# Inputs laid out for TensorE: ctx and feed-forward weights with the contracted dimension first, x and out by token

## The chip, the cores and the metric

The kernel runs on one core of one Trainium2 chip. The metric is the device time in microseconds (us) of one execution. The kernel before took 460.31 us, the median of three runs (459.64 to 460.33). What is done on the host with the inputs and the output is not in that time.

## The reference

One gated cross-attention block with a feed-forward block, for 32 batches of 128 tokens with 128 features, 16 heads of 64:

```python
def attention(q, k, v):                       # q = layernorm(x), k = v = ctx, per batch
    qh, kh, vh = split_heads(q @ Wq), split_heads(k @ Wk), split_heads(v @ Wv)
    dots = einsum('bhid,bhjd->bhij', qh, kh) * 64 ** -0.5
    dots = where(mask | causal, -max, dots)
    return merge_heads(softmax(dots) @ vh) @ Wo + bo
def linear(x, W, b, A, B):                    # W: (out, in), fake-quantised to 8 bits
    s = max(abs(W)) / 127
    Wq = clip(round(W / s), -128, 127) * s
    return x @ Wq.T + b + 2.0 * (x @ A.T) @ B.T
x = x + tanh(g_xattn) * attention(layernorm(x), ctx, ctx)
x = x + tanh(g_ffn) * linear(gelu(linear(layernorm(x), W_fc, ...)), W_proj, ...)
```

All is float32. W_fc is 512 x 128, W_proj 128 x 512, the A and B have rank 16.

## The kernel before, in words

The five engines run their own programs, written out by hand, and wait for one another on counted semaphores. Nothing is planned by a tool: the order in each engine's function is the order of its work.

**Slots.** The work is cut into slots, one per batch; `slot(i, c)` exists once per engine. Slots 0 and 1 stand alone, 2 to 17 are in a loop of four rounds of four slots, 18 to 32 are written out. In slot b TensorE does, in order: the scores of batch b (line 837), half of the turns of the probabilities of batch b-1 (line 849), the output projection of batch b-2 (line 879), a filler if there is one, the other half of the turns, six jobs (projections of q and k for the next pair of batches, and of the values of batch b, lines 770 to 772), in odd slots the turn of the pair after next (line 779), and the attention product of batch b-1 (line 867). TensorE waits before the scores for the values of the batch before to be copied out by VectorE (line 472).

**Turns.** A projection needs its input with the features on the partitions. x is normalised by token, then turned by TensorE with a multiplication by the identity; ctx is loaded by token, two batches at a time by SP into a double buffer C (`load_ctx`, line 174), and turned beside x. `turn` is four transposes into one bank, two of x and two of ctx. ScalarE then copies the bank, rounded to the type float32r (`turn_hi`, line 335), and VectorE subtracts this from the bank (`turn_lo`, line 465): a projection is three products of high and low parts (`split3`).

**GpSimd** normalises the probabilities (line 253): in slot b the fourth group of batch b-1, then three groups of batch b, each behind VectorE's reciprocals. In odd slots it also makes the reciprocal deviations of the pair after next (line 241) and, last in the slot, adds the gated bias to that pair's x (line 247).

**Weights of the feed-forward.** They are prepared in slots 18 to 26 by fillers. TensorE turns B (slots 18 and 19), turns the maxima (20, 21), multiplies A and B (23, 24) and turns the quantised weights W (25, 26). VectorE takes the maxima of both W (18), copies the turned B (18, 19), quantises in three passes each (21, 22), adds the product of A and B (23, 24), and makes the low part of W_fc (25) and the gated W_proj (26). VectorE's filler stands ahead of its second copy of the values in even slots.

**The start.** SP and ScalarE issue the loads. TensorE multiplies the identity with itself (`warm`, four and three times, two instructions each), with the turn of the first ctx pair between, then makes the first projections of k and q (line 935) in two steps, as the parts of the weights come in. VectorE and GpSimd make the low parts of the weights Wk, Wq and Wv. Before slot 2 VectorE waits for the rest of x and of the mask.

**The end.** After slot 31 the feed-forward runs in eight groups of four batches (lines 1017 to 1047), and SP stores each group of 512 tokens; the last in two halves.

Of the kernel before, what the change touches and what calls it, by code (L numbers as in the profile page):

```python
# [6 lines left out]
F32 = mybir.dt.float32  # L7
F32R = mybir.dt.float32r
ALU = mybir.AluOpType
# [47 lines left out]
def build(nc, x, ctx, mask, g_xattn, g_ffn, Wq, Wk, Wv, Wo, bo, W_fc, b_fc, A_fc, B_fc, W_proj,  # L57
          b_proj, A_proj, B_proj, out):
    st = ExitStack()
    with st:  # L60
# [3 lines left out]
        def sem(name):  # L64
# [3 lines left out]
        C = sb("C", [P, 2, 2 * P])  # L68
# [36 lines left out]
        Bfc = sb("Bfc", [P, CHUNKS, RANK])  # L105
        Bpr = sb("Bpr", [P, RANK])
        BT = sb("BT", [RANK, FF + P])
# [10 lines left out]
        xn2 = (xn[:, :].rearrange("p a t -> p (a t)"), C[:, :].rearrange("p a t -> p (a t)"))  # L118
# [3 lines left out]
            for n in ("A0", "A1", "A2", "A3", "T0", "T1", "O0", "O1"))  # L122
# [6 lines left out]
        (ld_wq0, ld_wq1, ld_wk0, ld_wk1, ld_x0, ld_x1, ld_x2, ld_c0, ld_c1, ld_mask0, ld_mask, ld_wv0,  # L129
         ld_wv1, ld_wo, ld_bias, ld_gate, ld_ffn, ld_lora) = (sem(n) for n in (  # L130
             "ld_wq0", "ld_wq1", "ld_wk0", "ld_wk1", "ld_x0", "ld_x1", "ld_x2", "ld_c0", "ld_c1",
# [4 lines left out]
         gbias_ready, bT_turned, bT_ready, lora_ready, wprep, wmax_turned, wm_turned, w1_hi_ready,  # L136
         w12_ready) = (sem(n) for n in (
             "ident_set", "consts_set", "w_hi", "wq_lo", "wk_lo0", "wk_lo1", "wv_hi", "wv_lo",
             "gates_ready", "wo_ready", "gbias_ready", "bT_turned", "bT_ready", "lora_ready",
             "wprep", "wmax_turned", "wm_turned", "w1_hi_ready", "w12_ready"))  # L140


        (c0_turned, c0_hi, c0_lo, qk0_dve) = (
            sem(n) for n in ("c0_turned", "c0_hi", "c0_lo", "qk0_dve"))
# [17 lines left out]
        x_v = x.rearrange("b p d -> p b d")  # L162
        c_v = ctx.rearrange("b p d -> p b d")
        out_v = out.rearrange("b p d -> p b d")
        X_b = X[:, :].rearrange("p (b d) -> p b d", d=P)
        HALF = INNER // 2
# [6 lines left out]
        def _(sp):  # L173
            def load_ctx(i, c):
                if c >= 2:
                    sp.wait_ge(turn_done, 2 * i + c - 1)
                sp.dma_start(C[:, c % 2, :].rearrange("p (b d) -> p b d", d=P),
                             c_v[:, bass.ds(4 * i + 2 * c, 2), :]).then_inc((ld_c0, ld_c1)[c % 2], 16)

            maskb_v = mask.rearrange("(a b) j -> a (b j)", a=1)  # L180
            load_ctx(0, 0)
# [5 lines left out]
            load_ctx(0, 1)  # L187
# [12 lines left out]
            sp.dma_start(Wf[:, 0, :].rearrange("p (c d) -> p c d", d=P),  # L200
                         W_fc.rearrange("(c p) d -> p c d", p=P)).then_inc(ld_ffn, 16)
# [3 lines left out]
            sp.dma_start(Bfc[:, :, :], B_fc.rearrange("(c p) r -> p c r", p=P)).then_inc(ld_lora, 16)  # L205
            sp.dma_start(Bpr[:, :], B_proj).then_inc(ld_lora, 16)
            with nc.allow_non_contiguous_dma(reason="512 biases, once"):
                sp.dma_start(bfc[:, :], b_fc.rearrange("(c p) -> p c", p=P)).then_inc(ld_lora, 16)

            with sp.Fori(0, PAIRS // 2 - 1) as i:  # L210
                load_ctx(i, 2)
                load_ctx(i, 3)

            for c in range(GROUPS - 1):
                sp.wait_ge(f_out, c + 1)
                sp.dma_start(out_v[:, 4 * c:4 * c + 4, :], X_b[:, 4 * c:4 * c + 4, :])\
                    .then_inc(stored, 16)
            for n in range(2):
                b = BATCHES - 4 + 2 * n
                sp.wait_ge(f_out, GROUPS + n)  # L220
                sp.dma_start(out_v[:, b:b + 2, :], X_b[:, b:b + 2, :]).then_inc(stored, 16)
# [4 lines left out]
        def _(pool):  # L226
# [28 lines left out]

            def slot(i, c):
# [8 lines left out]
                if ahead:  # L265
                    pair_resid(i, c // 2 + 2)

# [20 lines left out]
            wk_split()  # L288
            pair_rstd(0, 1)
# [5 lines left out]
            pair_resid(0, 1)  # L295
            slot(0, 1)
# [14 lines left out]

            for b in range(LAST + LEAD, BATCHES + 1):
# [10 lines left out]
        def _(act):  # L323
            act.dma_start(X_b[:, 0:2], x_v[:, 0:2]).then_inc(ld_x0, 16)
            act.dma_start(Wk_raw[:, HALF:], Wk[:, HALF:]).then_inc(ld_wk1, 16)
            act.dma_start(Wq_raw[:, 0:HALF], Wq[:, 0:HALF]).then_inc(ld_wq0, 16)
            act.dma_start(X_b[:, 2:6], x_v[:, 2:6]).then_inc(ld_x1, 16)
# [7 lines left out]
            def turn_hi(i, c, bank):  # L335
                act.wait_ge(turn_done, 2 * i + c + 1)
                act.activation(tT_hi[:, c % 2, :], bank[:, :], ACT.Copy).then_inc(thi_done, 1)
# [51 lines left out]
            act.wait_ge(c0_turned, 1)  # L389
            act.activation(tT_hi[:, 0, 2 * P:], T0[:, 2 * P:], ACT.Copy).then_inc(c0_hi, 1)  # L390
# [21 lines left out]
            def weight_1_hi():  # L412
                act.wait_ge(wm_turned, 1)
                act.activation(W1_hi[:, :], O1[:, :], ACT.Copy).then_inc(w1_hi_ready, 1)
# [12 lines left out]
            fillers = {25: weight_1_hi, 31: lambda: turned_hi(0), 32: lambda: turned_hi(1)}  # L427
# [10 lines left out]
        def _(dve):  # L438
# [26 lines left out]
            def turn_lo(i, c, bank):  # L465
                dve.wait_ge(thi_done, 2 * i + c + 1)
                dve.tensor_tensor(tT_lo[:, c % 2, :], bank[:, :], tT_hi[:, c % 2, :].bitcast(F32),  # L467
                                  ALU.subtract).then_inc(tlo_done, 1)
# [121 lines left out]
            pair_stats(0, 0)  # L590
            dve.wait_ge(c0_hi, 1)
# [496 lines left out]
```

## Time and profile before

| | |
|---|---|
| median of three runs | 460.31 us |
| the profiled execution | 460.25 us |
| its span, from the first to the last instruction | 458.4 us |
| TensorE's first instruction, a warm-up matmul | 1.54 us after the span's start |
| TensorE (matmul) busy | 449.3 us, 98% of the span |
| VectorE busy | 348.9 us, 76% |
| ScalarE busy | 334.9 us, 73% |
| GpSimd busy | 179.0 us, 39% |
| DMA | 10.21 MB, most of it in the first 23 us |

Engines are named PE (TensorE matmul), PEld (its weight loads), DVE (VectorE), ACT (ScalarE), POOL (GpSimd) and SP. A row of the timeline has the start, the time taken, the engine, the line, the operation, what it writes and reads with shapes, how many instructions were merged, and in brackets the idle time of the engine before it with what ended it. Matmuls are pipelined: the time of one contains that in which the next has begun already, so the distance of starts tells what one costs in a dense run. A float32 matmul is two instructions, a transpose one.

### The profile page before, as it was taken

What the parts mean: (1) busy time and instruction counts of PE and PEld (TensorE: products, weight loads), DVE (VectorE), ACT (ScalarE), POOL (GpSimd) and SP (SyncE); (2) the same over time, 40 slices, a digit from 0 to 9 for tenths busy, and PEclk for the clock granted to TensorE, in tenths of its full rate; (3) what the DMA queues carried; (4) which work ended last, traced back from release to release, by engine and by line L of the source; (5) the groups of instructions that cost most, each with busy time, mean ns of one, the idle gap of its engine ahead of it and who ended that gap; (6) DMA issues with size and microseconds to landing.
All of it is one profiled execution on the core that took longest, in us unless ns stands there. A gap on an engine that the chain in (4) does not pass through costs nothing.

```text
span 458.4 us, 13773 instructions
## 1 busy us (share of the span) xinstructions
PE 449.3 (98%) x4519; PEld 415.3 (91%) x4519; DVE 348.9 (76%) x1684; ACT 334.9 (73%) x1279; POOL 179.0 (39%) x189
## 2 busy tenths in 40 slices
PE   8889999999999999999999999999999999999997
PEld 7779999999999999999989999889999998899897
DVE  4878878787877878787888898878879879735541
ACT  3798777777777777777778887677777778645532
POOL 2464434344443344343434333344345445423420
DMA  7910000000000000000000000000000000001012
GB/s 223 277 27 13 2 14 2 11 0 11 0 11 0 11 0 11 0 11 0 12 2 13 2 9 6 1 14 1 2 1 2 2 1 3 1 1 46 27 44 69
DMA packets 14988, 10.21 MB, mean 22 GB/s; under 512 B 2177, under 2 KB 13073, under 8 KB 14945
## 3 DMA queue, kind: packets, MB, share of 16 engines
q1 hardware_dynamic: 13712, 8.48, 6.5%
q10 hardware_dynamic: 1232, 1.18, 0.8%
q8 instruction: 24, 0.39, 0.4%
q14 instruction: 20, 0.16, 0.1%
HBM read 7.56 MB, written 2.10 MB: 21 GB/s over the span
## 4 chain that ended last, share of the span: by engine, by line
PE 92%; DVE 4%; issue 1%; POOL 1%; DMA 1%; ACT 0%; SPq 0%; DVEq 0%; POOLq 0%
PE A L837 13%; PE T L849 13%; PE O L879 12%; PE O L867 12%; PE A L770 10%; PE A L772 10%; PE A L771 10%; PE T L1044 6%; PE A L779 1%; DVE v L472 1%; DVE prob L495 1%; PE A L935 1%; DMA prob<-in_L_xattn_Wk 1%; POOL prob L253 1%; PE O L1013 1%
## 5 line engine op out<-in xcount | busy, mean ns | idle before, releaser
L253 POOL TENSOR_TENSOR prob<-prob,invsum 128x512 f32<-128x512 f32 x128 | 133.4, 1046 | 222.3 <-DVE invsum L503 222.3
L347 ACT ACTIVATE prob<-prob,rowmin 128x128 f32<-128x128 f32 x512 | 198.0, 393 | 1.3 <-DVE rowmin L495 1.3
L495 DVE CUSTOM_DVE_ANT_0 prob<-A,bias 128x128 f32<-128x128 f32 x512 | 112.9, 286 | 15.3 <-PE A L837 14.4
L347 ACT ACTIVATION_READ_ACCUMULATOR prob<-prob,rowmin 128x1 f32 x512 | 98.8, 193 | 0.0
L356 ACT ACTIVATE probT<-T 128x512 f32<-128x512 f32 x64 | 37.7, 589 | 78.8 <-PE T L849 78.7
L849 PE MATMUL T<-ident,prob 128*128 128x128 f32 x512 | 68.9, 277 | 1.1 <-POOL prob L253 1.0
L837 PE MATMUL A<-qk 64*128 64x128 f32 x1024 | 65.8, 278 | 1.8 <-DVE v L472 1.1
L341 ACT ACTIVATE qk<-A 128x512 f32<-128x512 f32 x120 | 65.0, 587 | 2.6 <-PE A L772 1.9
L837 PEld LDWEIGHTS A<-qk 64*128 64x128 f32 x1024 | 59.8, 188 | 7.3 <-issue 6.3
L867 PEld LDWEIGHTS O<-probT,v 128*64 128x64 f32 x1024 | 55.2, 137 | 9.5 <-issue 8.9
L472 DVE COPY v<-A 128x512 f32<-128x512 f32 x64 | 43.8, 686 | 26.3 <-PE A L772 25.5
L867 PE MATMUL O<-probT,v 128*64 128x128 f32 x1024 | 63.2, 276 | 0.4 <-DVE tT_lo L706 0.4
L879 PE MATMUL O<-Wo_sb,headT 128*128 128x128 f32 x512 | 62.9, 275 | 0.0
L849 PEld LDWEIGHTS T<-ident,prob 128*128 128x128 f32 x512 | 56.4, 141 | 6.6 <-POOL prob L253 1.7
L879 PEld LDWEIGHTS O<-Wo_sb,headT 128*128 128x128 f32 x512 | 60.0, 192 | 0.1
L516 DVE COPY headT<-O 128x512 f32<-128x512 f32 x64 | 43.2, 687 | 5.9 <-PE O L867 5.8
L509 DVE COPY probT<-T 128x512 f32<-128x512 f32 x64 | 43.7, 683 | 3.9 <-PE T L849 3.9
L495 DVE DVE_READ_ACCUMULATOR2_ANT rowmin<- 128x1 f32 x512 | 42.4, 83 | 0.0
L424 ACT ACTIVATE v<-A,bfc 128x512 f32<-128x512 f32 x32 | 21.7, 689 | 22.3 <-PE A L772 22.1
L770 PE MATMUL A<-tT_hi,Wq_hi 128*128 128x256 f32 x120 | 36.2, 302 | 0.7 <-DVE tT_lo L467 0.7
L771 PE MATMUL A<-tT_lo,Wq_hi 128*128 128x256 f32 x120 | 33.5, 279 | 0.0
L770 PE MATMUL A<-tT_hi,Wk_hi 128*128 128x256 f32 x120 | 33.5, 279 | 0.0
(159 smaller groups left out, 741.0 us busy)
## 6 DMA issues: line engine op xcount, KB each, us to landing
C<-in_ctx SPq DMA_DIRECT2D x16, 128.0 KB, 2.1
out<-X SPq DMA_DIRECT2D x7, 256.0 KB, 2.3
Wo_sb<-in_L_xattn_Wo SPq DMA_DIRECT2D x1, 512.0 KB, 7.8
maskb<-in_mask_BxS_bf SPq DMA_DIRECT2D x1, 448.0 KB, 13.0
prob<-in_L_xattn_Wk SPq DMA_DIRECT2D x1, 256.0 KB, 4.0
prob<-in_L_xattn_Wk ACTq DMA_DIRECT2D x1, 256.0 KB, 4.1
prob<-in_L_xattn_Wq SPq DMA_DIRECT2D x1, 256.0 KB, 5.5
prob<-in_L_xattn_Wq ACTq DMA_DIRECT2D x1, 256.0 KB, 6.8
```

The costliest lines, as they stand in the source:

```text
L253: pool.tensor_tensor(pr, pr, invsum[:, c % 2, 4 * g:4 * g + 4].unsqueeze(2) .to_broadcast([P, 4, P]), ALU.mult).then_inc(prob_done, 1)
L341: act.activation(qk[:, c % 2, j], bank[:, :].rearrange("p (a t) -> p a t", a=2), ACT.Copy).then_inc(qk_out, 1)
L347: e = act.activation(prob[:, c % 2, h, :], prob[:, c % 2, h, :], ACT.Exp, bias=rowmin[:, c % 2, h:h + 1], scale=-1.0, accum_out=rowsum[:, ...
L472: dve.tensor_copy(v[:, c % 2, w // 2, 512 * (w % 2):512 * (w % 2) + 512], bank[:, :])\
L495: m = dve.tensor_tensor_reduce(prob[:, c % 2, h, :], A[g][:, n * P:n * P + P], bias[:, c % 2, :], 1.0, FMAX, ALU.add, ALU.min, rowmin[:, c ...
L770: pe.matmul(dst, w_hi, m_hi, start=True, stop=False)
L771: pe.matmul(dst, w_hi, m_lo, start=False, stop=False)
L772: return pe.matmul(dst, w_lo, m_hi, start=False, stop=True)
L837: m = pe.matmul(A[2 * (j // 4) + e][:, j % 4 * P:j % 4 * P + P], qk[rows, par, j, 0, q], qk[rows, par, j, 1, q], start=True, stop=True)
L849: t = pe.transpose(T[g % 2][:, n * P:n * P + P], prob[:, c % 2, 4 * g + n, :], ident[:, :])
L867: m = pe.matmul(O[j // 4][DH * e:DH * e + DH, j % 4 * P:j % 4 * P + P], v[:, par, r, col:col + DH], probT[:, place(j, e), :], start=True, ...
L879: m = pe.matmul(O0[:, 0:P], headT[:, j * P:j * P + P], Wo_sb[:, j, :], start=(j == 0), stop=(j == FEATS - 1))
```

## The change

The host hands over ctx as features x (batch, token), W_fc, W_proj and both B with the contracted dimension first, and x by token with all batches of a token side by side; out comes back in that form and is put in order by the host. In the kernel:

- All of ctx stays on the chip (CT). It is loaded in three pieces: pair 0, pair 1, and, ahead of Wo, the rest of x and the rest of the mask on SP's queue, the other 28 batches. `load_ctx` goes.
- A turn has the two transposes of x alone; `turn_hi` and `turn_lo` work on half the columns. The high and low parts of ctx are made by GpSimd (`ctx_split`, a copy and a subtraction of 128x256), last in its odd slots; the first pair's by VectorE at the start. The next slot's projections wait for it.
- The turns of B and of W and their copies go. The maxima are taken in slots 18 and 19, the quantisations are in 22 and 23, the products of A and B in 24 and 25, the rounding of W_fc by ScalarE in 26. GpSimd makes the low part of W_fc and the gated W_proj, at the end of its slot 26.
- The warm-up is twelve matmuls in one piece instead of four and three.

```diff
-            load_ctx(0, 0)
+            sp.dma_start(CT[:, 0:2 * P], ctx[:, 0:2 * P]).then_inc(ld_c0, 16)
...
-            load_ctx(0, 1)
+            sp.dma_start(CT[:, 2 * P:4 * P], ctx[:, 2 * P:4 * P]).then_inc(ld_c1, 16)
...
-            sp.dma_start(Wo_sb[:, :, :], Wo.rearrange("(q p) d -> p q d", p=P)).then_inc(ld_wo, 16)
-            sp.dma_start(X_b[:, 6:BATCHES], x_v[:, 6:BATCHES]).then_inc(ld_x2, 16)
+            sp.dma_start(CT[:, 4 * P:], ctx[:, 4 * P:]).then_inc(ld_c2, 16)
+            sp.dma_start(Wo_sb[:, :, :], Wo.rearrange("p (q d) -> p q d", d=P)).then_inc(ld_wo, 16)
+            sp.dma_start(X[:, 6 * P:], x[:, 6 * P:]).then_inc(ld_x2, 16)
...
-            with sp.Fori(0, PAIRS // 2 - 1) as i:
-                load_ctx(i, 2)
-                load_ctx(i, 3)
...
+            def ctx_split(i, c):
+                if c >= 2:
+                    pool.wait_ge(v_done, 4 * (2 * i + c - 1))
+                keys, of = (slice(None), c % 2, slice(2 * P, 4 * P)), bass.ds((4 * i + 2 * c) * P, 2 * P)
+                pool.tensor_copy(tT_hi[keys], CT[:, of]).then_inc(ctx_hi, 1)
+                pool.wait_ge(ctx_hi, 2 * i + c)
+                pool.sem_inc(pool_passed, 1)
+                pool.tensor_tensor(tT_lo[keys], CT[:, of], tT_hi[keys].bitcast(F32), ALU.subtract)\
+                    .then_inc(ctx_lo, 1)
...
                 if ahead:
                     pair_resid(i, c // 2 + 2)
+                    ctx_split(i, c // 2 + 2)
...
             pair_rstd(0, 0)
             wk_split()
+            pool.wait_ge(ld_c1, 16)
+            ctx_split(0, 1)
             pair_rstd(0, 1)
             wv_split(0)
             wv_split(1)
...
+                if b == 26:
+                    weight_1_lo()
+                    weight_2()
...
-                pe.wait_ge((ld_c0, ld_c1)[c % 2], 16 * (i + c // 2 + 1))
-                for n in range(4):
-                    m = pe.transpose(bank[:, n * P:n * P + P],
-                                     (xn, C)[n // 2][:, c % 2, n % 2 * P:n % 2 * P + P], ident[:, :])
+                for r in range(2):
+                    m = pe.transpose(bank[:, r * P:r * P + P], xn[:, c % 2, r * P:r * P + P], ident[:, :])
                 m.then_inc(turn_done, 1)
...
                     if which == 0:
                         pe.wait_ge(tlo_done, 2 * i + pair + 1)
+                        pe.wait_ge(ctx_lo, 2 * i + pair)
...
             pe.wait_ge(ident_set, 2)
-            warm(4)
-            pe.wait_ge(ld_c0, 16)
-            first_turn(C, T0, 2 * P).then_inc(c0_turned, 1)
-            warm(3)
+            warm(12)
             pe.wait_ge(c0_lo, 1)
             pe.wait_ge(w_hi, 1)
...
-            fillers = {18: lambda: lora_b(0), 19: lambda: lora_b(1), 20: turn_range, 21: turn_max,
-                       23: lambda: lora_ba(0), 24: lambda: lora_ba(1), 25: lambda: turn_weights(0),
-                       26: lambda: turn_weights(1), 31: lambda: turn_x(0), 32: lambda: turn_x(1)}
+            fillers = {20: turn_range, 21: turn_max, 24: lambda: lora_ba(0), 25: lambda: lora_ba(1),
+                       31: lambda: turn_x(0), 32: lambda: turn_x(1)}
```

## Rows read from the trace of the kernel before

**Rows 1.** The chain that ended last, by engine (page, part 4).

```profile
PE 92%; DVE 4%; issue 1%; POOL 1%; DMA 1%; ACT 0%; SPq 0%; DVEq 0%; POOLq 0%
```

**Rows 2.** Timeline of TensorE: the scores that open slots 16, 18, 19, 22, 23, 24, 26, 27.

```profile
202.22 2.06 PE L837 MATMUL A<-qk 64*128 64x128 f32 x32
...
226.16 2.06 PE L837 MATMUL A<-qk 64*128 64x128 f32 x32
...
238.76 2.06 PE L837 MATMUL A<-qk 64*128 64x128 f32 x32 [0.38 <-DVE v L472]
...
275.33 2.06 PE L837 MATMUL A<-qk 64*128 64x128 f32 x32
...
287.83 2.06 PE L837 MATMUL A<-qk 64*128 64x128 f32 x32 [0.71 <-DVE v L472]
...
301.23 2.06 PE L837 MATMUL A<-qk 64*128 64x128 f32 x32
...
326.75 2.06 PE L837 MATMUL A<-qk 64*128 64x128 f32 x32
...
338.89 2.06 PE L837 MATMUL A<-qk 64*128 64x128 f32 x32
```

**Rows 3.** Timeline of TensorE, a turn at the end of slot 15.

```profile
199.80 0.38 PE L779 MATMUL A<-ident,xn 128*128 128x128 f32 x2
200.01 0.38 PE L779 MATMUL A<-ident,C 128*128 128x128 f32 x2
```

**Rows 4.** Groups of TensorE by line and shape: count, busy us, mean ns, idle before.

```profile
L779 PE MATMUL A<-ident,C 128*128 128x128 f32 x28 | 5.3, 273 | 0.0
```

**Rows 5.** Groups of GpSimd by line and shape, columns as in rows 4.

```profile
L276 POOL TENSOR_TENSOR Wv_lo<-probT,Wv_hi 128x512 fp32r<-128x512 f32 x2 | 2.5, 1285 | 0.4 <-ACT Wv_hi L333 0.4
```

**Rows 6.** Timeline of GpSimd, the end of slot 27 and its next operation but one.

```profile
350.15 0.73 POOL L247 TENSOR_TENSOR X<-X,gbias 128x256 f32<-128x256 f32 x1
...
354.31 1.04 POOL L253 TENSOR_TENSOR prob<-prob,invsum 128x512 f32<-128x512 f32 x1 [2.45 <-DVE invsum L503]
```

**Rows 7.** Timeline of the start, all engines.

```profile
5.27 1.15 ACT L333 ACTIVATE Wk_hi<-prob 128x512 fp32r<-128x512 f32 x2 [0.26 <-DMA prob<-in_L_xattn_Wk]
...
6.04 0.55 PE L935 MATMUL A<-tT_hi,Wk_hi 128*128 128x256 f32 x1 [0.72 <-ACT Wk_hi L333]
...
8.97 0.42 DVE L597 TENSOR_TENSOR tT_lo<-T,tT_hi 128x256 fp32r<-128x256 f32 x1 [2.30 <-ACT tT_hi L394]
...
9.51 1.29 DVE L575 SCALAR_TENSOR_TENSOR Wq_lo<-prob,Wq_hi 128x512 fp32r<-128x512 f32 x2
...
12.96 2.53 POOL L276 TENSOR_TENSOR Wv_lo<-probT,Wv_hi 128x512 fp32r<-128x512 f32 x2 [0.39 <-ACT Wv_hi L333]
...
13.97 2.11 PE L837 MATMUL A<-qk 64*128 64x128 f32 x32
...
16.16 0.60 DVE L459 TENSOR_SCALAR xn<-X,meanvar,rstd 128x128 f32<-128x128 f32 x2
...
34.96 2.06 PE L837 MATMUL A<-qk 64*128 64x128 f32 x32
```

**Rows 8.** The chain that ended last, in order of time: start, us, what.

```profile
9.37 1.25 PE O L935 x6
...
11.32 1.36 PE A L935 x12
```

**Rows 9.** Loads of ctx: time from issue to landing.

```profile
DMA to landing us min/median/max: 2.0/2.1/8.1
```

**Rows 10.** Timeline in slot 15: VectorE's normalisation and GpSimd beside it.

```profile
195.88 1.30 DVE L459 TENSOR_SCALAR xn<-X,meanvar,rstd 128x128 f32 x2
...
196.04 1.05 POOL L253 TENSOR_TENSOR prob<-prob,invsum 128x512 f32<-128x512 f32 x1 [0.87 <-DVE invsum L503]
```

**Rows 11.** By stretches: us, engines' busy us (count), granted clock, DMA share, GB/s.

```profile
20.00:22.00 2.00, 2.00 (x17) 1.89 (x17) 1.89 (x7) 1.29 (x3) 1.44 (x2) 1.00 1.01 301
22.00:24.00 2.00, 1.31 (x17) 1.11 (x18) 0.59 (x3) 1.89 (x7) 0.64 (x1) 1.00 0.65 131
```

More of the change, by code:

```diff
@@ L204, in _ @@
             sp.dma_start(Apr[:, :], A_proj).then_inc(ld_lora, 16)
[L205 to L208, printed above, removed]
-            with sp.Fori(0, PAIRS // 2 - 1) as i:
-                load_ctx(i, 2)
-                load_ctx(i, 3)
+            sp.dma_start(BfcT[:, :], B_fc).then_inc(ld_lora, 16)
+            sp.dma_start(BprT[:, :], B_proj).then_inc(ld_lora, 16)
+            sp.dma_start(bfc[:, :], b_fc).then_inc(ld_lora, 16)
             for c in range(GROUPS - 1):
                 sp.wait_ge(f_out, c + 1)
-                sp.dma_start(out_v[:, 4 * c:4 * c + 4, :], X_b[:, 4 * c:4 * c + 4, :])\
+                sp.dma_start(out[:, 4 * c * P:(4 * c + 4) * P], X[:, 4 * c * P:(4 * c + 4) * P])\
                     .then_inc(stored, 16)
@@ L220, in _ @@
                 sp.wait_ge(f_out, GROUPS + n)
-                sp.dma_start(out_v[:, b:b + 2, :], X_b[:, b:b + 2, :]).then_inc(stored, 16)
+                sp.dma_start(out[:, b * P:(b + 2) * P], X[:, b * P:(b + 2) * P]).then_inc(stored, 16)
             sp.wait_ge(stored, 16 * (GROUPS + 1))
@@ L615, in gate_wo, with weight_range @@
                     .then_inc(wo_ready, 1)
-            def weight_range():
+            def weight_range(n):
                 dve.wait_ge(ld_ffn, 32)
-                for n in range(2):
-                    dve.tensor_reduce(wabs[:, n:n + 1], Wf[:, n, :], AX.X, ALU.max,
-                                      apply_absolute_value=True).then_inc(wprep, 1)
+                dve.tensor_reduce(wabs[:, n:n + 1], Wf[:, n, :], AX.X, ALU.max,
+                                  apply_absolute_value=True).then_inc(wprep, 1)
             def weight_max():
@@ L923, in slot, with first_turn @@
                     attend(i, c - 1, filler_read.get(4 * i + c) if filler else None)
-            def first_turn(src, bank, at):
+            def first_turn(bank):
                 for r in range(2):
-                    m = pe.transpose(bank[:, at + r * P:at + r * P + P], src[:, 0, r * P:r * P + P],
-                                     ident[:, :])
-                return m
+                    m = pe.transpose(bank[:, r * P:r * P + P], xn[:, 0, r * P:r * P + P], ident[:, :])
+                m.then_inc(turn_done, 1)
             def first_project(W_hi, W_lo, j, at, part=range(3)):
@@ L971, in _, with lora_ba @@
                     slot(i, c)
[L973 removed]
+            def lora_ba(n):
                 pe.wait_ge(ld_lora, 80)
                 if n == 0:
+                    m = pe.matmul(O1[:, :], Afc[:, :], BfcT[:, :], start=True, stop=True)
+                else:
                     for c in range(CHUNKS):
[L977 to L986 removed]
+                        m = pe.matmul(O1[:, c * P:c * P + P], Apr[:, c * P:c * P + P], BprT[:, :],
                                       start=True, stop=True)
[L988 to L989 removed]
                 m.then_inc(lora_ready, 1)
[L992 to L996 removed]
             def turn_range():
@@ L1070, with lay @@
         "L0_ffn_B_fc", "L0_ffn_W_proj", "L0_ffn_b_proj", "L0_ffn_A_proj", "L0_ffn_B_proj"]
+def lay(name, a):
+    if name == "x":
+        a = a.transpose(1, 0, 2).reshape(P, BATCHES * P)
+    elif name == "ctx_1024":
+        a = a.transpose(2, 0, 1).reshape(P, BATCHES * P)
+    elif name == "L0_xattn_Wo":
+        a = a.reshape(FEATS, P, P).transpose(1, 0, 2).reshape(P, FEATS * P)
+    elif name == "L0_ffn_W_proj":
+        a = a.T.reshape(CHUNKS, P, P).transpose(1, 0, 2).reshape(P, FF)
+    elif name == "L0_ffn_b_fc":
+        a = a.reshape(CHUNKS, P).T
+    elif name in ("L0_ffn_W_fc", "L0_ffn_B_fc", "L0_ffn_B_proj"):
+        a = a.T
+    return np.ascontiguousarray(a)
 def kernel(**inputs):
@@ L1079 @@
     for name in _INS:
-        a = np.ascontiguousarray(inputs[name])
+        a = lay(name, np.asarray(inputs[name]))
         arrays[f"in_{name}"] = a
@@ L1083 @@
                                    kind="ExternalInput").ap())
-    args.append(nc.dram_tensor("out", (BATCHES, P, P), F32, kind="ExternalOutput").ap())
+    args.append(nc.dram_tensor("out", (P, BATCHES * P), F32, kind="ExternalOutput").ap())
     build(nc, *args)
     r = run_bass_kernel_spmd(nc, [arrays], core_ids=[0])
-    return r.results[0]["out"]
+    return np.ascontiguousarray(r.results[0]["out"].reshape(P, BATCHES, P).transpose(1, 0, 2))
```

120 lines of the change are left out of this document (42 added, 78 removed).

## The prediction

> **What bounds the kernel now.** The engines' busy shares put TensorE far ahead, but they overstate it, since matmuls overlap. So I went to the chain of waits: 92% of what ended last is TensorE [rows 1]. From here I go by start-to-start times in the timeline. There the loop over batches is dense: a pair of slots, each as long as a batch, takes 202.22 to 226.16 = 23.94 us [rows 2], with no idle time on TensorE. Three stretches are not dense: the start, where every engine waits in turn; slots 18 to 26, where the feed-forward weights are prepared; and the last store. What TensorE no longer does in the loop comes off the end; what other engines do counts only where TensorE waits for it.
>
> **Part 1, the ctx turns in the loop.** Of each turn's four transposes the two of ctx go. The two of x start at 199.80, the two of ctx at 200.01 [rows 3]: a pair of transposes is worth 0.21 us. Those of ctx in the loop's slots are 28 instructions [rows 4], so 14 pairs: 14 x 0.21 = **3.0 us** saved. ScalarE's and VectorE's halves of the split shrink too, but they run beside attention and nothing waits for them.
>
> What comes in their place is GpSimd's: a 128x256 copy and a 128x256 subtraction per pair, queued behind the residual addition at the end of an odd slot. No row shows that copy. Its nearest row is GpSimd's own two-input 128x256, 0.73 us [rows 6]; as a ceiling I keep its subtraction of 128x512 into the same rounded type, 1.285 [rows 5]. It passes the columns of a copy at the least, so it cannot be free or a gain. I take 0.73 each, 1.5 us with the wait between them, and keep 2.7 as the upper end. Queued behind the split is the normalisation of the odd batch's fourth group, for which TensorE's turns of the next slot wait. In the window read the residual addition ends at 350.88 and that normalisation starts at 354.31, when VectorE's reciprocals are there [rows 6]: 3.4 us of room, less the 0.2 by which the slot shortens. Both ends fit, so the split costs nothing. The wait that the copy carries, for the projection of the values, has ended by then, as projections end before attention. TensorE's new wait for the split stands in the next slot's projections, later still. If the cover were gone, everything over 3.2 us per pair would be on the path, 14 times.
>
> **Part 2, the weights in slots 18 to 26.** From 226.16 to 338.89 nine slots take 112.73 us [rows 2]. Undisturbed, four pairs and one even slot (23.94 less the 0.43 of a turn, halved: 11.75) make 107.5, so preparation costs 5.2. Slot by slot, against 11.75 for an even and 12.19 for an odd one:
> - 18: 12.60, 0.85 too long: four transposes of B, and 0.38 us of waiting for a copy of the values, which is queued on VectorE behind two maxima and the copy of the turned B. Transposes and copy go, the second maximum moves on: 0.85 saved; 0.45 if the maximum that stays still delays it.
> - 19 to 21: 36.57 against 36.13, 0.44 too long. A transpose and a small copy leave, a maximum comes to 19, the first quantisation leaves 21: I take half of it, 0.2 saved.
> - 22: 12.50, 0.75 too long, 0.71 of it waiting for the values behind a quantisation. Another quantisation stands there now: 0 saved.
> - 23: 13.40, 1.21 too long: the first product of A and B. It moves to 24, and a quantisation comes, which in an odd slot (21) caused no wait: 1.2 saved.
> - 24 and 25: 25.52 against 23.94, 1.58 too long (one product, four transposes). Now two products, at slot 23's 1.2 each: 0.8 lost.
> - 26: 12.14, 0.39 too long, for four transposes: saved. ScalarE's rounding moves here from 25, to the same place in its queue, where TensorE waited for nothing.
>
> Together 0.85 + 0.2 + 1.2 - 0.8 + 0.4 = 1.85; I take **1.8 us**, from 1.2 to 2.4. GpSimd's two new weight passes are queued behind slot 26's last normalisation; at 1.285 each [rows 5] they take 2.6 of the 3.4 us of room found in part 1, and no ctx split stands there.
>
> **Part 3, the start.** TensorE's first projection starts at 6.04, behind ScalarE's first rounded weights, and these behind a load [rows 7]: taking the turn of ctx out of that chain gains nothing there. But what follows runs slowly. The view by stretches gives a granted clock of 1.00 throughout [rows 11], yet six equal projections take 1.25 us from 9.37, and twelve take 1.36 from 11.32 [rows 8]: 0.21 and 0.11 apart, the spacings of 1.2 and of 2.4 GHz. Ahead of 6.04 TensorE had been idle for 0.72 us. Twelve warm-up matmuls are 24 instructions; 0.21 apart they last from 1.5 to 6.6, with no gap. So the projections begin up to 0.6 late, but in the better case fast, and the 4.4 us up to 10.45 become 2.2. For the first scores (13.97 now) the ends are 0.6 late and 1.0 early; no more, because VectorE's split of Wq (9.51 to 10.80) waits for loads, and statistics and copies of q and k are queued behind it. I take 0.9 early, as an unbroken run of matmuls is what preceded the rise.
>
> Against that, GpSimd now splits the second ctx pair ahead of the Wv splits, and that pair's load takes 8.1 us from its issue near 3.2 [rows 9], to 11.3. The Wv splits go from 12.96 to 15.49 [rows 7] to about 13.4 to 16.0. VectorE normalises the second pair at 16.16 and would at 15.2, beside GpSimd. Two such VectorE operations take 0.60 us alone [rows 7], and 1.30 when one of GpSimd's starts beside them [rows 10]. So most of the gain is lost again: the normalisation ends 0.2 earlier than now, and the half-size subtraction behind it (0.42 [rows 7] for about 0.7) adds 0.3. **Start: 0.5 us** saved, from -0.6 to 1.3.
>
> The Trainium skill, page "SBUF — State Buffer", section "SBUF: two separate sides", calls this an exclusive lock: a GpSimd operation and a VectorE operation in a two-port mode, or with two SBUF inputs, shut one another out for a whole instruction. It speaks against giving GpSimd the splits. By it the start is worth the 0.5; without it 1.3, and the time would be 454.0. In the loop it changes nothing, as VectorE reads PSUM while the split runs.
>
> **Part 4, loads and stores.** 28 batches of ctx (1.8 MB) now stand on SP's queue ahead of Wo, x and the mask. The start's loads end in the stretch from 22 to 24 us; at the 301 GB/s of the stretch before [rows 11] the new load adds 6.1, which makes 30 at the latest. VectorE asks for x and the mask ahead of slot 2, just before its scores (34.96 now [rows 7], 34.5 then). Hidden, by 4 us; the same bytes per pair leave the loop, where TensorE never waited for them. The last store has rows of 1 KB instead of 512 B: **0.1 us**, between 0 and 0.3.
>
> **Sum.** The profiled execution took 460.25 us, 1.85 more than its span and 0.06 under the median of 460.31. 460.25 - 3.0 - 1.8 - 0.5 - 0.1 = 454.85, **454.8 us**.
>
> **Rivals.**
> - *The start gains in full* (453.7): longer rows bring the loads sooner, the second ctx pair is split before the Wv splits are due, and VectorE meets neither: 1.3 instead of 0.5, and 0.3 from the loads. For it: x and ctx come in rows of 1 KB and more. Against it: their place on the queues is the same.
> - *The start gives back* (455.9): the warm-up ends at 6.6 and the projections are slow all the same, -0.6 instead of 0.5. For it: the warm-up ran before, too, and the spacing halved only at 10.45.
> - *GpSimd becomes late* (slower): over 3.2 us per split, the fourth group's normalisation delays the turns in every even slot. It decides from 3.2 + 5.4/14 = 3.6 us on; with both operations at twice the dearest row (2.6 us each), 14 x 2.0 = 28 more, 483 us. Against it: at that size the row has 0.73.
> - *The first loads come late* (457): the mask lands 2 us after it is asked for, if from 11 us on the rate falls to half. Against it: the 301 GB/s.
>
> **How the numbers follow.** Forecast 0.56, full start 0.20, start gives back 0.15, late loads 0.04, late GpSimd 0.05. The range 452.4 to 457.2 takes in the bounds of start and weights together (453.4 to 456.6) and about 0.8 either way for waits that a dense loop may hide. A measurement of this kernel tells 0.2%, 0.9 us, from no change. All cases but the late GpSimd lie under 459.4, a tail of the late loads aside: faster 0.93, same 0.03, slower 0.04.
>
> **What would show it.** Right: pairs of slots near 23.7; slots 18, 23 and 26 at the undisturbed length, 24 and 25 about 1.2 over it; first scores near 13.1, with projections 0.11 apart from the first; GpSimd's split under 1.6 us and over before the next normalisation. Wrong: turns in even slots that wait for GpSimd; an engine idle behind a load ahead of slot 2; projections that begin 0.21 apart after 6.6.

## The result and the profile after

The changed kernel takes 454.45 us, the median of four runs (454.01 to 454.66), against 460.32 of the kernel before (four runs beside it, 459.64 to 461.0): a ratio of 0.9871, with a 95% interval of 0.9854 to 0.9888. The forecast of 454.8 us was 0.35 us too high. The profiled execution took 454.01 us, 1.81 more than its span of 452.2, so it is the fastest of the four.

The chain that ended last, by engine (page of the kernel after, part 4), is still TensorE's [rows 1]. The share of loads has gone from 1% to 2%; the line behind it on the page names the mask:

```profile
PE 92%; DVE 4%; DMA 2%; issue 1%; POOL 1%; SPq 0%; DVEq 0%; POOLq 0%
```

The timeline of TensorE after, the scores that open slots 16, 18, 19, 22, 23, 24, 26 and 27, the same slots as [rows 2]:

```profile
199.29 2.06 PE L829 MATMUL A<-qk 64*128 64x128 f32 x32
...
222.99 2.06 PE L829 MATMUL A<-qk 64*128 64x128 f32 x32
...
234.70 2.06 PE L829 MATMUL A<-qk 64*128 64x128 f32 x32
...
270.72 2.06 PE L829 MATMUL A<-qk 64*128 64x128 f32 x32
...
283.21 2.06 PE L829 MATMUL A<-qk 64*128 64x128 f32 x32 [0.71 <-DVE v L485]
...
295.15 2.06 PE L829 MATMUL A<-qk 64*128 64x128 f32 x32
...
321.28 2.06 PE L829 MATMUL A<-qk 64*128 64x128 f32 x32
...
332.99 2.06 PE L829 MATMUL A<-qk 64*128 64x128 f32 x32
```

A pair of slots is 222.99 - 199.29 = 23.70 us, 0.24 shorter than before. Slots 18 to 26 take 110.00 instead of 112.73. Of the two waits for the values in [rows 2], the one ahead of slot 19 is gone and the one ahead of slot 23 has stayed, 0.71 as before.

GpSimd's timeline after, at the end of slot 15 (start, us, engine, line, operation; in brackets the idle time before it):

```profile
198.75 0.40 POOL L247 CAST tT_hi<-CT 128x256 fp32r x1
199.34 0.73 POOL L250 TENSOR_TENSOR tT_lo<-CT,tT_hi 128x256 fp32r<-128x256 f32 x1 [0.19 <-POOL tT_hi L247]
202.62 1.04 POOL L239 TENSOR_TENSOR prob<-prob,invsum 128x512 f32<-128x512 f32 x1 [2.56 <-DVE invsum L516]
```

The split begins at 198.75 and ends at 200.07, 1.32 us in all. Then GpSimd is idle for 2.56 us until VectorE's reciprocals let it go on: the split is hidden. The least idle time that any of the 14 splits leaves is 0.99 us, in slot 28, then 1.16 in slot 2.

The start, VectorE's timeline after:

```profile
9.30 0.29 DVE L494 SCALAR_TENSOR_TENSOR bias<-maskb,causal 128x128 f32<-128x128 uint8 x1 [0.82 <-DMA maskb<-in_mask_BxS_bf]
9.51 1.28 DVE L588 SCALAR_TENSOR_TENSOR Wq_lo<-prob,Wq_hi 128x512 fp32r<-128x512 f32 x2
...
11.62 0.17 DVE L463 TENSOR_SCALAR meanvar<-meanvar 128x2 f32<-128x2 f32 x1
...
15.38 0.71 DVE L471 TENSOR_SCALAR xn<-X,meanvar,rstd 128x128 f32<-128x128 f32 x2
```

And TensorE's, in the same execution:

```profile
1.53 4.91 PE L932 MATMUL T<-ident 128*128 128x128 f32 x24 [1.53 <-POOL ident L217]
...
6.40 0.28 PE L925 MATMUL A<-tT_lo,Wk_hi 128*128 128x256 f32 x1
6.52 0.28 PE L925 MATMUL A<-tT_hi,Wk_hi 128*128 128x256 f32 x1
...
10.25 0.39 PE L925 MATMUL A<-tT_hi,Wq_hi 128*128 128x256 f32 x1 [0.73 <-DVE Wq_lo L588]
...
13.19 2.29 PE L829 MATMUL A<-qk 64*128 64x128 f32 x32
...
22.20 2.06 PE L829 MATMUL A<-qk 64*128 64x128 f32 x32 [0.69 <-ACT qk L355]
```

The last row is slot 1's scores. The projections of k run 0.12 apart from 6.40 on, as forecast. But TensorE then stands for 0.73 us: the split of Wq starts at 9.51, to the hundredth where it started before [rows 7]. Ahead of it in VectorE's queue is the first use of the mask, and the mask's load lands at 9.3.

Loads, two rows of the page of after (part 6: KB, us from issue to landing), and by stretches the two that answer to [rows 11]:

```profile
CT<-in_ctx SPq DMA_DIRECT2D x1, 1792.0 KB, 13.0
...
maskb<-in_mask_BxS_bf SPq DMA_DIRECT2D x1, 448.0 KB, 15.5
```

```profile
20.00:22.00 2.00, 1.51 (x12) 1.31 (x12) 1.46 (x7) 1.64 (x3) 1.40 (x2) 1.00 1.01 422
22.00:24.00 2.00, 1.80 (x32) 1.80 (x32) 0.27 (x2) 2.00 (x12) 0.03 (x1) 1.00 0.94 385
```

The mask, issued at 11.19, is there at 26.7; the scores of slot 2, for which it is wanted, start at 33.67.

### The profile page after: what moved, and what is told of

Its sections match the earlier page's. It is cut to its first block, busy times and chain, and to the rows that moved or that the text cites. A ratio compares the mean times of both kernels' runs of the same rounds, so it can differ in the third digit from the quotient of the medians.

```text
span 452.2 us, 13681 instructions
## 1 busy us (share of the span) xinstructions
PE 443.9 (98%) x4484; PEld 409.7 (91%) x4484; DVE 344.0 (76%) x1681; ACT 329.6 (73%) x1278; POOL 197.7 (44%) x221
## 2 busy tenths in 40 slices
DMA packets 4636, 10.21 MB, mean 23 GB/s; under 512 B 944, under 2 KB 2000, under 8 KB 4336
## 4 chain that ended last, share of the span: by engine, by line
PE 92%; DVE 4%; DMA 2%; issue 1%; POOL 1%; SPq 0%; DVEq 0%; POOLq 0%
PE A L829 13%; PE T L841 13%; PE O L859 13%; PE O L871 12%; PE A L763 11%; PE A L765 10%; PE A L764 10%; PE T L1016 6%; DMA maskb<-in_mask_BxS_bf 2%; DVE prob L508 1%; DVE v L485 1%; POOL prob L239 1%; PE A L771 1%; PE O L985 1%; PE A L925 0%
```

## The experiments

All medians are in us. The kernels were measured in three groups, each on one chip beside the kernel before, whose median there is given in brackets: base, turns put back, short warm-up and split between the Wv splits (459.82); the two with the mask's use moved, odd quantisations and long split (460.05); split last, weight turns and the three parts together (459.79). A difference between two groups is surer by the traces than by the medians. Line numbers are those of each experiment's own kernel; most have moved by a line or more.

**The change again, as a base.**

> The changed kernel itself, on this chip, as the mark for the three that share it: 454.4 us, with the kernel before at 460.3 (ratio 0.987). Theory: of the 6 us some 3.1 are TensorE's transposes in the loop's 14 turns, 1.85 the weight slots, 1.1 the start, so that a profile again shows first scores near 13.2 and pairs of slots at 23.66.

Measured 454.47 (454.11 to 454.97), ratio 0.9881 [0.9866, 0.9896]. This time the profile caught the slowest execution, 454.97. Loop and weights are those of the first profile; the start is not. From its timeline (VectorE and GpSimd):

```profile
9.87 0.29 DVE L494 SCALAR_TENSOR_TENSOR bias<-maskb,causal 128x128 f32<-128x128 uint8 x1 [0.81 <-DMA maskb<-in_mask_BxS_bf]
...
12.14 0.74 POOL L250 TENSOR_TENSOR tT_lo<-CT,tT_hi 128x256 fp32r<-128x256 f32 x1 [0.18 <-POOL tT_hi L247]
12.19 0.72 DVE L463 TENSOR_SCALAR meanvar<-meanvar 128x2 f32<-128x2 f32 x1
```

The mask came 0.57 later, and an operation on two columns, 0.17 us in the other execution, took 0.72: it started while GpSimd's subtraction ran and ended with it. The Trainium skill, page "SBUF — State Buffer", section "SBUF: two separate sides", says that of a VectorE operation in a two-port mode, or with two SBUF inputs, and a GpSimd operation, the one that comes second is shut out for the other's whole instruction. This row agrees, with 0.55 us for the smallest of operations; in which mode that operation ran, no row tells.

**TensorE's turns put back**, with nothing else of the change undone (the two extra transposes turn x once more into columns that nobody reads):

```diff
-                for r in range(2):
-                    m = pe.transpose(bank[:, r * P:r * P + P], xn[:, c % 2, r * P:r * P + P], ident[:, :])
+                for n in range(4):
+                    r = n % 2
+                    m = pe.transpose(bank[:, n * P:n * P + P], xn[:, c % 2, r * P:r * P + P], ident[:, :])
```

> The changed kernel with two more transposes in each turn (x turned a second time, into the half of the bank where ctx stood; nobody reads it). Theory, that the loop's gain is TensorE's own two transposes: 14 x 0.22 = 3.1 us come back, 457.5 us, pairs of slots at 23.88. Rival, that the loop's gain comes from the halved work of ScalarE and VectorE in the turn, or from the loads that left the loop: these stay as they are, so 454.4 us and pairs at 23.66.

Measured 457.28 (456.98 to 458.12), ratio 0.9944 [0.9930, 0.9957]: 2.81 more than the base. Its timeline of TensorE, a turn and the scores of slots 16 and 18:

```profile
199.55 0.60 PE L772 MATMUL A<-ident,xn 128*128 128x128 f32 x4
...
201.97 2.06 PE L830 MATMUL A<-qk 64*128 64x128 f32 x32
...
225.91 2.06 PE L830 MATMUL A<-qk 64*128 64x128 f32 x32
```

The pair is 23.94 again. The medians contain two different starts; from slot 1's scores to slot 31's the two traces take 358.57 and 355.36 us, so the 28 transposes are worth 3.21. So the loop's gain is TensorE's two transposes per turn, and not the lighter load of the other engines or of the queues.

**The warm-up short again**: `warm(7)`, as many matmuls as before, without the turn between.

```diff
-            warm(12)
+            warm(7)
```

> The changed kernel with seven warm-up matmuls in place of twelve, so that TensorE is idle for 1 us or more before its first projection. Theory, that the start's gain is the projections' speed: they begin at 6.0 to 6.2 but 0.21 us apart, Wq's projections are reached at 11 instead of 10.25, first scores near 14.0 instead of 13.2, 455.2 us. Rival, that the start's gain comes from the shorter chain of ctx and the longer rows of the loads: first scores near 13.2 and 454.4 us, or 0.1 less.

Measured 454.49 (454.25 to 454.87), ratio 0.9885 [0.9870, 0.9900]: no difference from the base. The theory, that the longer warm-up brings the start's gain, fell. The spacing of the projections did what was foreseen (the view by stretches gives a granted clock of 1.00 throughout, as before), TensorE's timeline with the short warm-up:

```profile
5.72 0.55 PE L925 MATMUL A<-tT_hi,Wk_hi 128*128 128x256 f32 x1 [0.83 <-ACT Wk_hi L347]
...
8.84 0.41 PE L925 MATMUL O<-tT_hi,Wk_hi 128*128 128x256 f32 x1
9.06 0.40 PE L925 MATMUL O<-tT_lo,Wk_hi 128*128 128x256 f32 x1
...
10.47 0.34 PE L925 MATMUL A<-tT_hi,Wq_hi 128*128 128x256 f32 x1
```

The projections of k are some 0.21 apart until 9.27 and end just as the low part of Wq is there. In the first profile, with the long warm-up, they end a microsecond sooner, and TensorE waits for it. That leaves little for the long warm-up to earn: with the short one TensorE reaches the projections of q at 10.47, and in the five profiles that share the changed kernel's start these begin at 10.25 to 10.82, so by these it is worth 0.2 us at most, less than the medians can tell.

**GpSimd's ctx split in the start moved between the two Wv splits**, so that the second of these meets VectorE's normalisation on purpose:

```diff
             wk_split()
-            pool.wait_ge(ld_c1, 16)
-            ctx_split(0, 1)
             pair_rstd(0, 1)
             wv_split(0)
+            pool.wait_ge(ld_c1, 16)
+            ctx_split(0, 1)
             wv_split(1)
```

> The changed kernel with GpSimd's split of the second ctx pair put between the two Wv splits instead of ahead of the reciprocal deviations, so that the second Wv split runs from about 14.9 to 16.2 and VectorE's normalisation of the second pair, due at 15.4, falls into it. Theory, that the two engines shut one another out for a whole operation, and that the start kept 1.1 us only because the operations happened to lie beside one another: normalisation ends at 16.8 instead of 16.1, 455.0 us. Rival, that the normalisation is merely slowed or not at all: 454.4 us.

Measured 454.84 (454.66 to 455.08), ratio 0.9890 [0.9875, 0.9905], 0.37 more than the base, with intervals that overlap. From its timeline:

```profile
15.51 1.28 POOL L274 TENSOR_TENSOR Wv_lo<-probT,Wv_hi 128x512 fp32r<-128x512 f32 x1
...
15.85 1.28 DVE L471 TENSOR_SCALAR xn<-X,meanvar,rstd 128x128 f32<-128x128 f32 x2
```

The pair of normalisations takes 1.28 instead of 0.60, and slot 0 takes 9.58 instead of the base's 8.87: the 0.7 that the prediction feared, produced at will. In this kernel the operation on two columns took 0.17, so slot 1's scores come at 23.24, against 23.11 in the base.

**ctx split behind the Wv splits and the normalisation**, so that it meets neither:

```diff
             wk_split()
-            pool.wait_ge(ld_c1, 16)
-            ctx_split(0, 1)
             pair_rstd(0, 1)
             wv_split(0)
             wv_split(1)
+            pool.wait_ge(ln_done, 2)
+            pool.wait_ge(ld_c1, 16)
+            ctx_split(0, 1)
```

> The changed kernel with GpSimd's split of the second ctx pair behind the two Wv splits and behind VectorE's normalisation of that pair, so that at the start it meets neither VectorE's small addition (0.72 instead of 0.17 us in one profile) nor the normalisation (1.28 instead of 0.60 in another). Theory, that the start gains on average less than 1.1 us because of these meetings: from the mask's landing to the scores of slot 1 some 0.4 us less, 454.0 us. Rival, that the start is set by the loads alone, whose landing differs from execution to execution: 454.4 us.

Measured 454.28 (454.03 to 454.44), ratio 0.9876: 0.19 under the base, but in another group, and within the spread of one kernel. The two operations take 0.17 and 0.60 as they should, and from the split of Wq to slot 1's scores it is 12.58 us (9.96 to 22.54) instead of the base's 13.03 (10.08 to 23.11). Counted from the mask's first use, as the theory does, 0.29 of its 0.4 are in the trace. That it shortens the median is not shown.

**The mask's first use moved behind the splits of Wq**, with the long and with the short warm-up:

```diff
-            dve.wait_ge(consts_set, 3)
-            dve.wait_ge(ld_mask0, 16)
-            batch_bias(0, 0)
             wq_split(0)
             wq_split(1)
+            dve.wait_ge(consts_set, 3)
+            dve.wait_ge(ld_mask0, 16)
+            batch_bias(0, 0)
```

> The changed kernel with VectorE's first mask bias moved behind the two splits of Wq. Theory, from the profiles so far: the start now ends at a load, since VectorE waits for the first mask (0.4 to 1.1 us) and the splits of Wq, for which TensorE waits, are queued behind it. Wq's projections start near 9.4 instead of 10.3 to 10.8, first scores 0.5 to 1.0 earlier, 453.8 us. Rival, that the loads of Wq, which land next, hold the splits just the same: 454.4 us.

> The same with seven warm-up matmuls instead of twelve. Theory, that the speed of the first projections is worth something only once the mask no longer covers it: Wq's projections start some 0.5 us later than with twelve, 454.2 us against 453.8. Rival, that the longer warm-up is worth nothing at all: the same time as with twelve.

Measured 454.23 (453.61 to 454.66) and, short, 454.04 (453.45 to 454.57), ratios 0.9872 [0.9852, 0.9892] and 0.9868 [0.9848, 0.9888]. Neither is a gain beyond the intervals. The timeline of the first (ScalarE and VectorE) has the next wait:

```profile
9.04 1.15 ACT L347 ACTIVATE Wq_hi<-prob 128x512 fp32r<-128x512 f32 x2 [0.37 <-DMA prob<-in_L_xattn_Wq]
...
9.71 1.29 DVE L588 SCALAR_TENSOR_TENSOR Wq_lo<-prob,Wq_hi 128x512 fp32r<-128x512 f32 x2 [0.57 <-ACT Wq_hi L347]
```

Behind the mask's load stands that of Wq itself, which was issued just ahead of it. The short warm-up's median is no worse here either, but its timeline (VectorE, then TensorE) shows what it costs once the mask no longer covers it:

```profile
9.21 1.29 DVE L588 SCALAR_TENSOR_TENSOR Wq_lo<-prob,Wq_hi 128x512 fp32r<-128x512 f32 x2
...
10.45 0.28 PE L925 MATMUL A<-tT_hi,Wq_hi 128*128 128x256 f32 x1
```

In this execution the split of Wq started 0.5 earlier than with the long warm-up, and TensorE, with no idle time before it, reached q 1.24 behind it instead of 0.75 (9.71 to 10.46). The half microsecond of the theory is there; the earlier load makes up for it, so the medians say nothing on the warm-up's length.

**The quantisations in odd slots**, 21 and 23 instead of 22 and 23:

```diff
-                if b in (22, 23):
-                    quantise(b - 22)
+                if b in (21, 23):
+                    quantise(b // 2 - 10)
```

> The changed kernel with the two quantisations in the odd slots 21 and 23 instead of 22 and 23. Theory: of the weights' cost 0.71 us is one wait, TensorE's for the copy of the values that VectorE holds back behind the quantisation in an even slot; in an odd slot VectorE has room for it. Slot 22 goes from 12.49 to 11.75, slot 21 gets at most 0.1 longer: 453.8 us. Rival, that the quantisation costs its 2 us of VectorE wherever it stands: the wait shows up before the scores of slot 22 instead, 454.4 us.

Measured 453.63 (453.60 to 453.75), ratio 0.9862 [0.9845, 0.9879]: 0.8 less than the base, which ran in another group, with intervals that overlap. TensorE's timeline, the scores of slots 21 to 24:

```profile
258.85 2.06 PE L829 MATMUL A<-qk 64*128 64x128 f32 x32
...
271.09 2.06 PE L829 MATMUL A<-qk 64*128 64x128 f32 x32
...
282.80 2.06 PE L829 MATMUL A<-qk 64*128 64x128 f32 x32
...
294.72 2.06 PE L829 MATMUL A<-qk 64*128 64x128 f32 x32
```

Slot 22 is 11.71, an undisturbed even slot, and the wait ahead of slot 23 is gone; slot 21 stays at 12.24. The three slots take 35.87 us against 36.66 in the first profile of the change, so the trace by itself shows the 0.8. So the 0.8 us that the kernel after loses in slot 22 comes from a quantisation ahead of VectorE's second copy of the values, which stands so only in even slots.

**The transposes of B and W put back in slots 18, 19, 23 and 26** (thirteen turns of the identity, to a bank that is free then; before, the four of slot 23 were in 25):

```diff
+            def turns(n):
+                for c in range(n):
+                    pe.transpose(O1[:, c * P:c * P + P], ident[:, :], ident[:, :])
...
-            fillers = {20: turn_range, 21: turn_max, 24: lambda: lora_ba(0), 25: lambda: lora_ba(1),
+            fillers = {18: lambda: turns(4), 19: lambda: turns(1), 23: lambda: turns(4),
+                       26: lambda: turns(4),
+                       20: turn_range, 21: turn_max, 24: lambda: lora_ba(0), 25: lambda: lora_ba(1),
```

> The changed kernel with thirteen transposes of the identity put on TensorE in the weight slots: four in 18, one in 19, four in 23, four in 26, as many as the turns of B and of W had been. Nobody reads them. Theory, that of the 1.85 us that the weight slots gained TensorE's turns are 13 x 0.11 = 1.4, and the rest a wait behind VectorE's copy and maxima: 1.4 us come back, slots 18, 23 and 26 at 12.2, 12.4 and 12.15 us, 455.9 us. Rival, that the slots had been longer for VectorE's and ScalarE's work on the turned weights, beside which the turns are hidden: 454.4 us.

Measured 455.79 (455.63 to 455.88), ratio 0.9909 [0.9894, 0.9924]: 1.32 over the base. TensorE's timeline, scores and four turns in slot 18:

```profile
223.31 2.06 PE L829 MATMUL A<-qk 64*128 64x128 f32 x32
...
228.02 0.60 PE L972 MATMUL O<-ident 128*128 128x128 f32 x4
...
235.51 2.06 PE L829 MATMUL A<-qk 64*128 64x128 f32 x32
```

Slot 18 grows from 11.71 to 12.20, 0.49 for four transposes that the row shows at 0.60, their overlap with the next matmul included. Slots 18 to 26 take 111.55 us against 110.00, so in the trace the thirteen are worth 1.55.

**GpSimd's split made long**: seven more subtractions of 128x256 in each, into a tile that nobody reads.

```diff
...
+                for n in range(7):
+                    pool.tensor_tensor(more[:, n], CT[:, of], tT_hi[keys].bitcast(F32), ALU.subtract)\
+                        .then_inc(more_done, 1)
                 pool.tensor_tensor(tT_lo[keys], CT[:, of], tT_hi[keys].bitcast(F32), ALU.subtract)\
```

> The changed kernel with seven more subtractions of 128x256 in each of GpSimd's ctx splits of the loop, written to a tile that nobody reads. Theory: a split starts at 198.75 in the profile and the next normalisation is due at 202.62, with 0.8 us more before TensorE asks for it; so 4.7 us are free and the split of now, 1.3 us, costs nothing. Seven more make it 6.2: 1.5 us late in each of 14 pairs, 21 us, 475 us, with TensorE's turns in even slots waiting for GpSimd. Rival, that GpSimd's time is on the path already: 14 x 4.9 = 69 us more, 523 us. Rival, that it never counts: 454.4 us.

Measured 489.44 (488.86 to 490.61), ratio 1.0642 [1.0617, 1.0668]. First what TensorE waited for (us in total, times, longest us), then TensorE's wait in slot 0, then GpSimd's timeline at the end of slot 15 and into 16:

```profile
PE T L849 <- POOL prob L241: 24.9, 15, 3.0
PE A L771 <- POOL Wv_lo L282: 4.0, 1, 4.0
```

```profile
19.90 0.76 PE L771 MATMUL A<-Wv_hi,tT_hi 128*128 128x512 f32 x1 [3.97 <-POOL Wv_lo L282]
```

```profile
218.17 0.40 POOL L249 CAST tT_hi<-CT 128x256 fp32r x1
218.92 4.86 POOL L256 TENSOR_TENSOR more<-CT,tT_hi 128x256 f32<-128x256 f32 x7 [0.35 <-POOL tT_hi L249]
223.72 0.73 POOL L258 TENSOR_TENSOR tT_lo<-CT,tT_hi 128x256 fp32r<-128x256 f32 x1
224.41 2.09 POOL L241 TENSOR_TENSOR prob<-prob,invsum 128x512 f32<-128x512 f32 x2
```

The split is 6.24 us, the normalisation follows without a gap, and the turns of the probabilities wait for it in every even slot: 13.46 against 11.73 (218.72 to 232.18), so 1.73 per pair. It is the mechanism of the late-GpSimd rival, in its place. The expectation was too low, and the trace says where. Of the 34.7 us between the spans of the two profiled executions (487.9 and the base's 453.2), 5.0 lie ahead of slot 1's scores, where the long split stands ahead of the Wv splits, and 29.6 in the 14 pairs. Eleven pairs cost 1.50 to 1.76 each; slots 2, 24 and 28 grow by 3.16, 3.16 and 4.78. In slot 2 the turns wait for 2.94. Behind the waits in slots 0, 24 and 28 (3.97, 1.40 and 3.02) TensorE's matmuls run slowly: the granted clock is 0.50, the level of 1.2 GHz, from 20 to 25, 330 to 333 and 385 to 387 us. Behind the 1.54 of slot 16 and the 2.94 of slot 2 it stays at 1.00. From 23.41 to 25.53 equal matmuls are 0.21 apart at 0.50, the spacing that the start shows at a granted clock of 1.00; why the view says 1.00 there stays open.

**The parts that helped, together**: quantisations in odd slots, the mask's use behind the Wq splits, ctx split last.

> Three edits to the changed kernel together: quantisations in slots 21 and 23 (alone 453.63), the first mask bias behind the splits of Wq (alone 454.23), GpSimd's split of the second ctx pair behind the normalisation. Theory, that they add up: 0.75 from slot 22 and 0.4 to 0.6 from the start, 453.2 us, first scores of slot 1 near 22.2. Rival, that only the slot's 0.75 remains: 453.7 us.

Measured 453.22 (five runs, 452.03 to 453.70), ratio 0.9852 [0.9836, 0.9868]: 1.2 under the base, of which 0.8 is the quantisation's. The other 0.4 is not clear of noise: the interval overlaps with that of the quantisations alone. From the timeline of its fastest execution:

```profile
8.30 1.29 DVE L589 SCALAR_TENSOR_TENSOR Wq_lo<-prob,Wq_hi 128x512 fp32r<-128x512 f32 x2 [0.27 <-ACT Wq_hi L348]
```

Here the load of Wq came early, and with the mask out of the way the split started at 8.30; slot 1's scores are at 20.99, 1.2 earlier than in the best execution of the kernel after. The early load is a draw, so this is what a start can be and not what the three edits bring.

## Why the prediction was right, point by point

**The turns in the loop: right.** Forecast 3.0 us, found 2.81 in the medians by putting them back, and 3.21 in the traces behind slot 1's scores, which leave the start out: 14 pairs at 0.23. The price of 0.21 came from two starts in a dense run [rows 3], not from the 273 ns of the group [rows 4], by which 28 transposes would have been 7.6 us.

**GpSimd's split: hidden, as said.** It takes 1.32 us where I took 1.5: the copy, which no row of before showed, is 0.40 and not 0.73. Room is larger than I read it in most pairs. With a split of 6.24 the loss was 1.73 in slot 16, so what fits there is some 4.5 us and not 3.2 to 3.6. One part of this is the window: the 3.4 us that I read at slots 27 and 28 hold another operation of GpSimd's of 1.02, so the room there was the 2.45 in the brackets [rows 6]; at the end of slot 15 it was 4.03 before. The other part is that the turns of the even slot can wait a little after the normalisation could have started. Slots 2 and 28 are tighter: their turns waited 2.94 and 3.02 with the long split, so that some 3 us fit there. This is an estimate, 6.24 less the wait and less the 0.2 by which slot 16's loss exceeded its wait. It is under the 3.2 I counted on and still twice the split.

**The weights: right, slot by slot.** Measured from the scores' starts, with the 0.21 of a turn taken out of each odd slot:

| slots | forecast us | found us |
|---|---|---|
| 18 | 0.85 | 12.60 - 11.71 = 0.89 |
| 19 to 21 | 0.2 | 36.57 - 36.02 - 0.42 = 0.13 |
| 22 | 0 | 12.50 - 12.49 = 0.01 |
| 23 | 1.2 | 13.40 - 11.94 - 0.21 = 1.25 |
| 24, 25 | -0.8 | 25.52 - 26.13 - 0.21 = -0.82 |
| 26 | 0.4 | 12.14 - 11.71 = 0.43 |

Together 1.89, against 1.85 worked out. Putting TensorE's thirteen turns back took 1.32 of it in the medians and 1.55 in the trace. What is left is about the wait of 0.38 ahead of slot 19 [rows 2]: with its four turns back slot 18 is 12.20, and it was 12.60. Which of VectorE's operations made that wait no run isolates. GpSimd's two passes over the weights (1.28 and 1.04 us, from 332.43 on) are hidden, as said: slot 27 is 11.93 long. Nothing was gained ahead of slot 23, where the wait for the values only changed its cause from one quantisation to another, as forecast; the run with odd slots shows that it could have gone.

**The start: the size held, the steps did not.** Forecast 0.5; the two profiled executions of the same kernel give 1.06 (454.01) and 0.15 (454.97), by the scores of slot 1. Three more profiles share that start up to one turn (turns put back, odd quantisations, weight turns) and have slot 1's scores at 23.02, 22.57 and 22.52. The five together give 0.58, against a single profile of before. But the sum had 0.9 gained ahead of slot 0's scores and 0.4 lost in slot 0. Found, in the five: slot 0's scores at 13.19 to 14.24, 13.78 on average and only 0.19 earlier than before; and slot 0 0.28 to 0.43 shorter (8.86 to 9.01 instead of 9.29), since the normalisation lost no more than 0.11 to GpSimd. Two errors of about 0.7 cancel, and that the 0.5 came out is luck.

The failing step is "I take 0.9 early, as an unbroken run of matmuls": the projections of k did run fast, as forecast, but that was worth 0.2 at most (454.49 in the median with the short warm-up, no difference). Nothing could be gained there beyond the split of Wq, which hangs on a load. I had named that limit ("because VectorE's split of Wq waits for loads") and priced it from the execution of before, in which the mask had landed already when VectorE came to it.

Two rows of before that the table below uses, the first projection of q and the scores of slot 1:

```profile
11.16 0.28 PE L935 MATMUL A<-tT_hi,Wq_hi 128*128 128x256 f32 x1
...
23.26 2.06 PE L837 MATMUL A<-qk 64*128 64x128 f32 x32 [0.69 <-ACT qk L341]
```

What decides the start can be read from four times in each trace, with the durations of VectorE's operation on two columns ("mean op") and of its pair of normalisations ("norm pair"):

| kernel | split of Wq starts | its first projection | scores of slot 0 | of slot 1 | mean op us | norm pair us |
|---|---|---|---|---|---|---|
| before | 9.51 | 11.16 | 13.97 | 23.26 | 0.17 | 0.60 |
| after | 9.51 | 10.25 | 13.19 | 22.20 | 0.17 | 0.71 |
| base, again | 10.08 | 10.82 | 14.24 | 23.11 | 0.72 | 0.60 |
| short warm-up | 9.69 | 10.47 | 13.76 | 22.64 | 0.63 | 0.60 |
| meeting on purpose | 9.99 | 10.73 | 13.66 | 23.24 | 0.17 | 1.28 |
| ctx split last | 9.96 | 10.70 | 13.64 | 22.54 | 0.17 | 0.60 |

Before, the first projection of q came 1.65 us behind the start of the split: TensorE was late. After, it comes 0.74 behind it, so VectorE and the load are. From there to slot 0's scores it is 2.93 where the mean operation takes 0.17, and 3.3 to 3.4 where it met GpSimd; slot 0 is 8.9 to 9.0 long, and 9.58 where the normalisation met GpSimd in full. The exclusion that I charged is real and was charged to the wrong operation: in the changed kernel it is mostly the small one, beside the ctx split, that is hit, for 0.45 to 0.55 us instead of 0.7. Whether it is hit depends on when the loads land, and that varies from one execution to the next.

**Loads and last store: right.** The mask landed at 26.7, earlier than the 30 given as the latest; the loads ran at 385 to 422 GB/s in these stretches where I had counted on 301. The rest of the loop shows no wait for it. By the letter, "an engine idle behind a load ahead of slot 2" did occur: VectorE stood for 0.82 us behind the mask's first piece. It was meant for the rest of x and of the mask, and the piece that mattered was not among the signs. The end gained under 0.1 us.

**The rivals.** "The start gains in full" is what the fastest execution looks like (1.06 of its 1.3). "The start gives back" did not occur by its own mechanism, as the projections were fast; yet in the base slot 0's scores came 0.27 later than before, with the mask late and the small operation shut out. Late loads ahead of slot 2 did not occur either. The late GpSimd is true as a mechanism and begins at a split of some 4.5 us, in the tightest slots at some 3.

## What to carry to other kernels

In a dense run price an operation by the distance of starts and take the gain where the trace is dense; there loop and weights came out within 0.2 us each. Where every engine waits for loads, ask of each gain what else the next operation waits for, queue by queue, and treat the landing times of one execution as one draw. When two terms of a sum hang on the same wait, check each by itself, since their errors can cancel. Work given to GpSimd was free in the loop, with room of some 4.5 us in most pairs and 3 in the tightest, and cost up to 0.7 us where it met an operation of VectorE from SBUF to SBUF, one of them on two columns only.

## What was not expected of the hardware

A VectorE operation on 128x2 elements took 0.62 to 0.72 us instead of 0.17 when it met GpSimd's subtraction, in six profiles of those above, so the loss does not scale with the size of VectorE's operation. GpSimd's rounding copy of 128x256 took 0.40 us, a little over half of its subtraction of the same size (0.73). And loads with rows of 1 KB and more moved 422 GB/s in the stretch where those of before moved 301, with 4636 packets in all instead of 14988 for the same 10.21 MB. Wo, which the kernel after also takes in another order, has rows of 4 KB there instead of 512 B. The loads in the two stretches are not the same ones, so that the row length is the cause is argued and not shown.
